# Moving the making of h two sequences ahead, and other tasks, in the attention loop of an adaLN transformer block

## The chip, the cores and the metric

One NeuronCore of one Trainium2 chip runs the whole block; the other cores are idle. The metric is the device time of one launch in microseconds (us), taken three times. The profile comes from one more execution of the same program.

The engines named below are TensorE (PE in the profile, with its weight loads as PEld), VectorE (DVE), ScalarE (ACT), GpSimd (POOL) and SyncE (SP), which here only issues DMAs. Each engine runs its own list of instructions strictly in order. The lists meet only at semaphores.

## The reference

There are 8 sequences of 512 tokens with 256 channels. For each sequence the reference computes, with a modulation `mod` made from a small condition vector:

```python
h = _layernorm(x) * (1 + ca) + sa
x = x + ga * attention(h)          # ga kept at least 0.25 away from zero
h = _layernorm(x) * (1 + cb) + sb
x = x + gb * ffn(h)

# attention: 16 heads of 16 content and 16 rope channels
kv_latent = h @ w_kv_down
k = concat(kv_latent @ w_kv_up_k, rope(h @ w_k_rope))
q = concat(h @ w_q_down @ w_q_up, rope(h @ w_q_rope))
out = softmax(q k^T * scale) @ (kv_latent @ w_kv_up_v) @ w_out

# ffn: W1, W3: 1024 x 256, a Walsh-Hadamard transform of hidden, W2: 256 x 1024
out = fwht(silu(h @ W1.T) * (h @ W3.T)) @ W2.T
```

Everything is float32. The kernel keeps this precision in TensorE by splitting an operand into a high part in `float32r` and the rest (`_hi` and `_lo`), and by three products of those parts.

## The kernel before

**Staging.** The attention of the 8 sequences runs in one software pipeline, the feed-forward part behind it. The pipeline has nine bodies of 16 steps. The first one (`FIRST`, k.b = -1) opens it. In the body of sequence b (`SECOND` for b = 0, `MIDDLE` for 1 to 6, `LAST` for 7) a step is one tile of 128 keys for a group of four heads. While the scores of sequence b are made, exponentiated and multiplied with v, the operands of sequence b + 1 are made by the tasks of the table `TASKS` (lines 190 to 196). Each task has a step, a name and the condition under which a body has it.

**A step on TensorE.** For j = 0 to 3 there is a max tile (L618: scores of 128 queries, six steps ahead, of which only the row maximum is wanted) and a score tile (L626: keys by queries, with the maxima subtracted in the product). Between the third max tile and the third score tile stand the step's tasks and then `prob_v` of the step before (L535: probabilities by v). In the body `FIRST` there are no score tiles; a filler product (L644) follows each max tile.

**The banks.** Max tiles turn through three banks of PSUM, score tiles through three others. Max tile n waits until VectorE has reduced the tile that was in its bank before (L617, normally tile n - 3; `long_steps = (3, 11)` turns the order round once at steps 3 and 11). Score tile n waits for the exponential of tile n - 3 (L625). All tasks share one bank (`MISC`): each waits until the task before it has been read (`bank_read`).

**VectorE.** It takes the maximum of each max tile (L979, four in a step). Between them, at fixed places (s, j), it does the other work: at j = 3, ahead of the fourth reduction, whatever the step's task left to it (`read_task`): three operations of the task `kvrope` (L1001, L1002 and L1008: cosine product, sine product, low part of the latent), the low part of a q or k product (L1022), the gated output of a task `out` (L923); the layer norm's statistics (L854, L863) and reciprocals of the softmax sums (L916) at the places in `NORMALISE_AT` and behind it; and in the body `SECOND`, at the head of steps 0 to 3, the four small operations of `guarded_gates` (L894 to L900).

**ScalarE.** Four exponentials in a step (L767), ahead of the third one at j = 2 the copy out of the step's task, and the parts of h: `modulate` (L705) reads a task `hT` and `h_hi_part` (L710) rounds it.

**GpSimd.** In the order of its own `body`: copies of the rope rows into the stacks (L1116, each 48 partitions by 4096), v (L1138), `h_lo` (L1093), the rope sums (L1153 to L1157), the normalised x (L1084, L1087), attention's output onto x (L1109).

**h.** A task `hT0` or `hT1` transposes normalised x on TensorE (L515, four transposes); `modulate`, `h_hi_part` and `h_lo_parts` make h from it. Before the change body b makes h of sequence b + 1 in its steps 0 and 1, and the first user is `kvrope` in step 3. `y_gated`, the gated output, lies in the memory of `h_raw`.

Of the kernel before, what the change touches and what calls it, by code (L numbers as in the profile page):

```python
# [30 lines left out]
def adaln_block(nc, x_in, first_in, wmod, wq_in, wb_in, w1t, w3t, w2t, trig_in, hada_in, out):  # L31
# [6 lines left out]
    P = 128  # L38
# [33 lines left out]
    with ctx:  # L72
# [117 lines left out]
        TASKS = [  # L190
# [5 lines left out]
        ]  # L196
        FIRST, SECOND = ("ln", "nxt"), ("cur", "ln", "nxt")
        MIDDLE, LAST = ("prev", "cur", "ln", "nxt"), ("prev", "cur", "ln", "ffn")

        FIRST_BANKS = {  # L200
            "hT0": (SCB, []), "hT1": (SCB + 1, []), "kvrope": (SCB + 2, []), "q0": (MISC, [(mod_sb, 2)]),
            "k0": (SCB, [(h_ready, 1)]), "v0": (MISC, [(lo_done, 1)]), "q1": (SCB + 2, [(kv_lo_done, 1), (rope_mul, 2)]),
            "k1": (PVB, [(w_hi_done, 2), (wq_lo_done, 1)]), "v1": (SCB, [(lo_done, 2)]), "maxT0": (MISC, [(v_evac, 1)]),
        }

        class Body:

# [36 lines left out]
        def task_before(k, name):  # L244

            sequence = {"prev": k.b - 1, "cur": k.b, "nxt": k.b + 1, "ln": k.b + 1, "ffn": 0}
            here = [(t[1], sequence[t[2]]) for t in k.tasks]
# [6 lines left out]
            before = [t for t in TASKS if t[2] in kinds][-1]  # L254
# [1007 lines left out]
```

## Time and profile before

| what | value |
|---|---|
| median of 3 runs | 803.62 us (803.61, 803.62, 805.72) |
| the profiled execution's own time | 803.13 us |
| its span, first to last instruction | 801.3 us |
| PE busy | 784.0 us, 98% |
| DVE busy | 519.2 us, 65% |
| ACT busy | 442.9 us, 55% |
| POOL busy | 385.7 us, 48% |
| share of PE in the chain that ended last | 90% |

The profiled execution took 0.49 us less than the median. Its span leaves 1.8 us outside the first and last instruction. A busy share says how long an engine had an instruction in it, not how fast it went: a matmul that streams 512 columns is listed with about 0.4 us although another one follows every 0.235 us, so a pause of 0.1 or 0.3 us between two of them hides inside PE's busy time and is seen only from the starts. In the timeline a row is one instruction, or several of one kind after each other (x4 is four of them), with the start of the first and the time from there to the end of the last.

### The profile page before, as it was taken

Reading aid. Unit: us, or ns where it says so; the run is one execution under the profiler, and the core shown is the slowest. Engines: PE = TensorE matmul, PEld = TensorE weight load, DVE = VectorE, ACT = ScalarE, POOL = GpSimd, SP = SyncE. Lnnn points to the kernel's source line nnn. Section 1 sums busy time; section 2 is a strip of 40 time slices with the busy share of each in tenths; the row PEclk is TensorE's granted clock in tenths of the full one; section 3 lists DMA queues with packets and bytes.
Section 4 is the critical chain, followed back from the end, with each engine's and each line's share of the span. In section 5 each row is a group of like instructions: output and inputs, shape, how many; then the busy total and the mean of one; then the engine's idle time right before and its main releaser. Section 6 shows DMA issues by size and latency. Waiting matters only on the chain.

```text
span 801.3 us, 12395 instructions
## 1 busy us (share of the span) xinstructions
PE 784.0 (98%) x4260; PEld 538.7 (67%) x4260; DVE 519.2 (65%) x929; ACT 442.9 (55%) x853; POOL 385.7 (48%) x298
## 2 busy tenths in 40 slices
PE   7999999999999999999999999999999999999997
PEld 4655555655655655655655654579888898988987
DVE  6798878778778778778778775673433425343242
ACT  3267677577677677677677686742413224242331
POOL 3574664764764764764764741463341422334111
PEclk9899999999999999999999999999999999999999
DMA  5702423323323223223223234001010101101010
GB/s 188 195 5 90 102 68 115 78 68 116 76 68 119 73 68 118 74 68 94 71 68 97 69 89 166 19 16 40 2 34 0 33 0 33 33 0 33 0 33 27
DMA packets 44976, 52.99 MB, mean 66 GB/s; under 512 B 14328, under 2 KB 26424, under 8 KB 44928
## 3 DMA queue, kind: packets, MB, share of 16 engines
q1 hardware_dynamic: 43648, 51.75, 21.8%
q10 hardware_dynamic: 1280, 0.62, 0.3%
q8 instruction: 26, 0.43, 0.2%
q14 instruction: 22, 0.18, 0.1%
HBM read 16.39 MB, written 4.47 MB: 26 GB/s over the span
## 4 chain that ended last, share of the span: by engine, by line
PE 90%; DVE 5%; DMA 2%; POOL 1%; ACT 1%; SPq 1%; issue 0%; POOLq 0%; DVEq 0%; ACTq 0%
PE ps L509 29%; PE ps L626 17%; PE ps L535 15%; PE ps L618 14%; PE ps L690 11%; DVE maxima L979 2%; PE ps L515 2%; DMA w_raw<-w2t 1%; DVE rope_s L1002 1%; DVE trig L1001 1%; DVE kv L1008 1%; DMA stack<-parts 0%; PE ps L554 0%; PE ps L575 0%; DMA x<-x_in 0%
## 5 line engine op out<-in xcount | busy, mean ns | idle before, releaser
L979 DVE TENSOR_REDUCE maxima<-ps 128x1 f32<-128x512 f32 x512 | 319.7, 681 | 73.1 <-PE ps L618 72.7
L767 ACT ACTIVATE probs<-ps 128x512 f32<-128x512 f32 x512 | 271.9, 607 | 110.6 <-PE ps L626 110.5
L626 PE MATMUL ps<-stack 97*128 97x512 f32 x512 | 215.0, 424 | 1.1 <-ACT probs L767 1.1
L618 PE MATMUL ps<-stack 96*128 96x512 f32 x512 | 207.8, 406 | 3.9 <-DVE maxima L979 2.2
L626 PEld LDWEIGHTS ps<-stack 97*128 97x128 f32 x512 | 96.2, 189 | 127.4 <-ACT probs L767 75.0
L535 PE MATMUL ps<-probs,v_ones 128*32 128x512 f32 x1024 | 136.4, 605 | 0.0
L825 ACT ACTIVATE silu_sb<-ps 128x512 f32<-128x512 f32 x64 | 38.3, 598 | 161.9 <-PE ps L509 161.9
L1116 POOL CAST stack<-rope_rows 48x4096 fp32r<-48x4096 f32 (+1 forms) x32 | 113.3, 3552 | 18.2 <-DMA rope_rows<-r_hi 18.0
L618 PEld LDWEIGHTS ps<-stack 96*128 96x128 f32 x512 | 97.8, 191 | 29.7 <-DVE maxima L979 11.3
L1038 DVE TENSOR_TENSOR hid<-ps,silu_sb 128x512 f32<-128x512 f32 x64 | 44.2, 690 | 97.2 <-PE ps L509 90.2
L509 PE MATMUL ps<-h_hi,w_hi 128*128 128x512 f32 x256 | 80.9, 397 | 0.0
L509 PE MATMUL ps<-h_hi,w_lo 128*128 128x512 f32 x256 | 80.4, 395 | 0.0
L509 PE MATMUL ps<-h_lo,w_hi 128*128 128x512 f32 x256 | 80.2, 394 | 0.0
L1093 POOL TENSOR_TENSOR h_lo<-h_raw,h_hi 128x512 fp32r<-128x512 f32 x30 | 38.8, 1304 | 82.4 <-ACT h_hi L710 82.1
L690 PE MATMUL ps<-w_lo,hid_hi 128*128 128x256 f32 x256 | 72.4, 283 | 0.0
L690 PE MATMUL ps<-w_hi,hid_lo 128*128 128x256 f32 x256 | 72.4, 283 | 0.0
L690 PE MATMUL ps<-w_hi,hid_hi 128*128 128x256 f32 x256 | 72.4, 283 | 0.0
L1210 POOL TENSOR_TENSOR x<-x,h_raw 128x256 f32 (+1 forms) x32 | 22.6, 736 | 77.1 <-DVE h_raw L1063 77.1
L509 PEld LDWEIGHTS ps<-h_lo,w_hi 128*128 128x128 f32 x256 | 48.3, 189 | 11.3
L509 PEld LDWEIGHTS ps<-h_hi,w_lo 128*128 128x128 f32 x256 | 48.2, 188 | 11.2
L1063 DVE TENSOR_TENSOR h_raw<-ps,gate_now 128x256 f32<-128x256 f32 x32 | 11.5, 419 | 67.5 <-PE ps L690 67.5
L509 PEld LDWEIGHTS ps<-h_hi,w_hi 128*128 128x128 f32 x256 | 47.1, 189 | 10.6 <-issue 0.8
(122 smaller groups left out, 982.6 us busy)
## 6 DMA issues: line engine op xcount, KB each, us to landing
stack<-parts SPq DMA_DIRECT2D x190, 128.0 KB, 2.7
x<-x_in SPq DMA_DIRECT2D x8, 512.0 KB, 4.0
attn<-pv_sb SPq DMA_DIRECT2D x32, 128.0 KB
inv<-inv_dram SPq DMA_DIRECT2D x16, 256.0 KB
out<-x SPq DMA_DIRECT2D x7, 512.0 KB, 3.1
gate_now<-gates_dram SPq DMA_DIRECT2D x16, 128.0 KB, 3.7
wmod_sb<-wmod SPq DMA_DIRECT2D x1, 1024.0 KB, 8.1
w_raw<-w2t SPq DMA_DIRECT2D x1, 1024.0 KB, 5.8
```

What stands on the lines that cost most here:

```text
L509: last = nc.tensor.matmul(dst, a, b, start=start and i == 0, stop=i == n_terms - 1)
L535: last = nc.tensor.matmul(ps[2 * HD * j:2 * HD * (j + 1), PVB, :], v_ones[:, pt, J * pg + j, :, :].rearrange("p d o -> p (d o)"), probs[:, ...
L618: nc.tensor.matmul(ps[:, MAXB + max_turn[at], :], stack[mg][0:MROW, 0, j, qt * P:(qt + 1) * P], stack[mg][0:MROW, 1, j, :], start=True, st ...
L626: nc.tensor.matmul(ps[:, SCB + sc_turn[at], :], stack[g][0:MROW + 1, 1, j, kt * P:(kt + 1) * P], stack[g][0:MROW + 1, 0, j, :], start=True ...
L690: last = nc.tensor.matmul(ps[:, OB + t, 0:D], h[:, m, rows], w[:, m, :], start=m == 0 and i == 0, stop=m == HT - 1 and i == 2)
L767: nc.scalar.activation(probs[:, s % 2, j, :], ps[:, SCB + sc_turn[J * s + j], :], ACT.Exp, scale=SCALE).then_inc(exp_done, 1)
L825: nc.scalar.activation(silu_sb[:, m % 2, :], ps[:, GB + m % 2, :], ACT.Silu).then_inc(silu_done, 1)
L979: nc.vector.tensor_reduce(out=maxima[mg % 2][:, TT * j + qt:TT * j + qt + 1], in_=ps[:, MAXB + max_turn[at], :], axis=AX.X, op=ALU.max).th ...
L1038: nc.vector.tensor_tensor(hid[:, m % 2, :], ps[:, UB + m % 2, :], silu_sb[:, m % 2, :], ALU.mult).then_inc(hid_done, 1)
L1093: nc.gpsimd.tensor_tensor(h_lo[:, i, :], h_raw[:, i, :], h_hi[:, i, :].bitcast(f32), ALU.subtract).then_inc(h_lo_done, 1)
L1116: nc.gpsimd.tensor_copy(stack[g][0:3 * HD, :, 0:heads, :], rope_rows.bitcast(f32).rearrange("p a (o s) -> p a o s", o=1).to_broadcast([3 * ...
L1210: nc.gpsimd.tensor_tensor(here, here, y_gated[:, t, :], ALU.add).then_inc(res_done, 1)
```

## The change

- The task table becomes three: `OPENING` for the first body, `STEADY` for the bodies of sequences 0 to 6, `CLOSING` for the last. A task now has a place in its step too: at the head, at the block (the only place before), or at the end.
- A task `hT` of body b now belongs to sequence b + 2. It stands in steps 12 and 15; h of sequence 1 is made at the end of the opening body's step 15. The last body has no such task. Sequence 0's own h keeps its place, under the names `in0` and `in1`.
- In a steady body q0 moves from step 4 to 1, q1 from 8 to 7, k1 from 9 to 8, v0 from 7 to 9, out1 from 12 to 13, v1 from step 13 to the head of step 15. A q task now waits for both halves of h.
- VectorE's three operations on `kvrope` are set apart: the first stays in step 3 at j = 3, the second goes to step 4 before the reduction of j = 0, the third to step 4 before that of j = 2.
- Layer norm statistics move from steps 7 and 8 to steps 0 and 6, their aggregation from step 11 to 8, one reciprocal from (2, 0) to (2, 2), the other from (11, 2) to (10, 2).
- `guarded_gates` moves from the heads of steps 0 to 3 to those of steps 10 to 13 of sequence 0's body.
- `y_gated` gets memory of its own, the gates' operands lie in it, and the reserve that the program keeps for dynamic DMAs is set to 2048.
- GpSimd's and ScalarE's lists follow: h_hi and h_lo of one half at step 13, of the other at the head of the next body; the wait for the rows of ones comes later in the opening body.

```diff
-        y_gated = h_raw[:, :, :].rearrange("p a (t d) -> p (a t) d", d=D)
+        y_gated = sb("y_gated", [P, TT, D])[:, :, :]
-        gate_in, gate_row, gate_sign = inv[0:B, 0, :], inv[0:B, 1, :], attn[0:B, 0, :]
+        gate_in, gate_sign = (y_gated[0:B, 2 * i:2 * i + 2, :].rearrange("p t d -> p (t d)") for i in range(2))
...
+        OPENING = [
...
+            (15, AT_END, "hT0", "ln"), (15, AT_END, "hT1", "ln"),
         ]
...
+        STEADY = [
+            (1, AT_BLOCK, "q0", "nxt"), (2, AT_BLOCK, "maxT1", "cur"), (3, AT_BLOCK, "kvrope", "nxt"),
...
+            (14, AT_BLOCK, "maxT0", "nxt"), (15, AT_HEAD, "v1", "nxt"), (15, AT_BLOCK, "hT1", "ln"),
+        ]
...
-        NORMALISE_AT = [(7, 0), (7, 2), (8, 0), (8, 2), (11, 0)]
+        NORMALISE_AT = {(0, 2): (0, 1), (6, 2): (2, 3), (8, 2): (TT,)}
+        NORMALISE_FIRST = {(7, 0): (0,), (7, 2): (1,), (8, 0): (2,), (8, 2): (3,), (11, 0): (TT,)}
...
                 elif name[0] == "q":
+                    wait(pe, h_hi_done, DT * (k.b + 2))
+                    wait(pe, h_lo_done, DT * (k.b + 2))
...
                     if k.kinds == FIRST and s == 4:
                         pe.wait_ge(wq_lo_done, 1)
-                    if k.kinds == FIRST and s == 5:
                         pe.wait_ge(wb_lo_done, 1)
...
+                    for name in k.at(s, AT_END):
+                        task(k, name)
...
-                        if s in (1, 2) and j == 0 and k.kinds != FIRST:
-                            h_hi_part(k.b + 1, s - 1)
+                        if (s, j) == (0, 0) and k.kinds != FIRST:
+                            h_hi_part(k.b + 1, 1)
+                        if (s, j) == (13, 0) and k.ln and k.kinds != FIRST:
+                            h_hi_part(k.b + 2, 0)
...
+                    for name in k.at(s, AT_END):
+                        read_task(k, name)
+                if k.kinds == FIRST:
+                    h_hi_part(k.b + 2, 0)
...
-                    if k.kinds == SECOND and s < 4:
-                        guarded_gates(s)
+                    if k.kinds == SECOND and s in (10, 11, 12, 13):
+                        guarded_gates(s - 10)
...
                     for j in range(J):
+                        if (s, j) == (2, 2) and k.prev:
+                            invert_sums(k.b - 1, 1)
+                        if k.nxt and k.cur and s == 4 and j in (0, 2):
+                            read_kvrope(k, 1 if j == 0 else 2)
...
-                        if (s, j) == (2, 0) and k.prev:
-                            invert_sums(k.b - 1, 1)
-                        if (s, j) == (11, 2) and k.cur:
+                        if (s, j) == (10, 2) and k.cur:
                             invert_sums(k.b, 0)
...
+            def read_kvrope(k, piece):
+                bank = k.bank("kvrope")
+                turned = rope_c[0:PART, :]
+                if piece == 0:
...
+                    nc.vector.tensor_tensor(turned, ps[LAT:LAT + PART, bank, :], trig[LAT:LAT + PART, :], ALU.mult).then_inc(rope_mul, 1)
+                elif piece == 1:
+                    nc.vector.tensor_tensor(rope_s[:, :], ps[LAT + PART:P, bank, :], trig[LAT + PART:P, :], ALU.mult).then_inc(rope_mul, 1)
...
+                else:
+                    wait(dve, kv_hi_done, k.b + 2)
+                    nc.vector.tensor_tensor(kv[LAT:P, :], ps[0:LAT, bank, :], kv[0:LAT, :].bitcast(f32), ALU.subtract).then_inc(kv_lo_done, 1)
...
                 if k.cur:
+                    h_lo_parts(k.b + 1, (1,))
+                    copy_rope(k.b, NG - 1, k.prev)
                     copy_v(k.b, NG - 1, k.prev)
-                    copy_rope(k.b, NG - 1, k.prev)
-                if k.kinds != FIRST:
-                    h_lo_parts(k.b + 1)
...
                 if k.prev:
-                    for i in range(2):
-                        add_attention(k.b - 1, i)
+                    add_attention(k.b - 1, 0)
                 if k.nxt:
                     copy_rope(k.b + 1, 2, k.cur)
+                if k.prev:
+                    add_attention(k.b - 1, 1)
+                if k.cur:
+                    normalise_attn(k.b, 0)
+                if k.ln and k.kinds != FIRST:
+                    h_lo_parts(k.b + 2, (0,))
...
-    nc = bacc.Bacc("TRN2", target_bir_lowering=False, num_devices=1)
+    nc = bacc.Bacc("TRN2", target_bir_lowering=False, num_devices=1, dynamic_dma_scratch_size=2048)
```

Three places where the lists of instructions differ follow. Line numbers are those of the kernel that the rows belong to.

VectorE around the task `kvrope` of a steady sequence. TENSOR_REDUCE is the maximum of a max tile, RECIPROCAL the inverse of softmax sums, `trig`, `rope_s` and `kv` the three operations on `kvrope`, `parts` the low part of a q or k product. Before:

```order
L916 RECIPROCAL sums<-sums 128x32
L979 TENSOR_REDUCE maxima<-ps 128x1 x6
L1001 TENSOR_TENSOR trig<-ps,trig 32x512
L1002 TENSOR_TENSOR rope_s<-ps,trig 32x512
L1008 TENSOR_TENSOR kv<-ps,kv 64x512
L979 TENSOR_REDUCE maxima<-ps 128x1 x4
L1022 TENSOR_TENSOR parts<-ps,parts 128x512
```

Now:

```order
L948 RECIPROCAL sums<-sums 128x32
L1012 TENSOR_REDUCE maxima<-ps 128x1 x5
L1023 TENSOR_TENSOR trig<-ps,trig 32x512
L1012 TENSOR_REDUCE maxima<-ps 128x1
L1025 TENSOR_TENSOR rope_s<-ps,trig 32x512
L1012 TENSOR_REDUCE maxima<-ps 128x1 x2
L1031 TENSOR_TENSOR kv<-ps,kv 64x512
L1012 TENSOR_REDUCE maxima<-ps 128x1 x5
L1062 TENSOR_TENSOR parts<-ps,parts 128x512
```

One and two reductions now stand between the three operations, and the reductions behind the third run to step 5's low part, since step 4 has no task any more.

ScalarE where the opening body ends and sequence 0's begins: `neg_max` is the last read of the opening body's step 14, ACT_TABLE_LOAD fetches the table of the exponential. Before:

```order
L806 ACTIVATE neg_max<-ps 16x128
L808 DMA stack<-neg_max 1x16x128
L767 ACT_TABLE_LOAD
L767 ACTIVATE probs<-ps 128x512 x2
L705 ACTIVATE h_raw<-ps,mod_t 128x512
L767 ACTIVATE probs<-ps 128x512 x2
L710 CAST h_hi<-h_raw 128x512
```

Now:

```order
L838 ACTIVATE neg_max<-ps 16x128
L840 DMA stack<-neg_max 1x16x128
L732 ACTIVATE h_raw<-ps,mod_t 128x512 x2
L737 CAST h_hi<-h_raw 128x512 x2
L799 ACT_TABLE_LOAD
L799 ACTIVATE probs<-ps 128x512 x6
L829 CAST parts<-ps 128x512
```

The four operations on h, and behind them the table load, now stand ahead of the first exponential.

VectorE in steps 10 to 13 of sequence 0's body in the changed kernel; the four operations on `y_gated` are `guarded_gates`, one at the head of each step:

```order
L926 TENSOR_SCALAR y_gated<-y_gated 8x512
L1012 TENSOR_REDUCE maxima0<-ps 128x1 x3
L948 RECIPROCAL sums<-sums 128x32
L1012 TENSOR_REDUCE maxima0<-ps 128x1
L928 TENSOR_SCALAR y_gated<-y_gated 8x512
L1012 TENSOR_REDUCE maxima0<-ps 128x1 x4
L930 TENSOR_TENSOR y_gated<-y_gated 8x512
L1012 TENSOR_REDUCE maxima0<-ps 128x1 x4
L932 SCALAR_TENSOR_TENSOR y_gated<-y_gated 8x512
```

and GpSimd's list for the same stretch, from the two rope copies of sequence 1 on:

```order
L1156 CAST stack<-rope_rows 48x4096 x2
L1115 TENSOR_TENSOR var_eps<-mean_var,eps_c 128x4
L1117 TENSOR_TENSOR rstd<-var_eps,half_c 128x4
L1124 TENSOR_TENSOR xn<-x,mean_var 128x512
L1127 TENSOR_TENSOR xn<-xn,rstd 128x512
L1124 TENSOR_TENSOR xn<-x,mean_var 128x512
L1127 TENSOR_TENSOR xn<-xn,rstd 128x512
L1156 CAST stack<-rope_rows 48x4096
L1138 TENSOR_TENSOR attn<-attn,inv 128x512
L1133 TENSOR_TENSOR h_lo<-h_raw,h_hi 128x512
```

Before, the four gate operations stood among the reductions of steps 0 to 3. The last CAST is the copy of the third group's rope rows, which waits for the last score tile of step 11 (`copy_rope(k.b + 1, 2, ...)`: `sc_full` at 3 x 16 tiles).

## Rows read from the trace of the kernel before

**Rows 1.** The page: engines' busy time; the chain that ended last, by engine

```profile
PE 784.0 (98%) x4260; PEld 538.7 (67%) x4260; DVE 519.2 (65%) x929; ACT 442.9 (55%) x853; POOL 385.7 (48%) x298
PE 90%; DVE 5%; DMA 2%; POOL 1%; ACT 1%; SPq 1%; issue 0%; POOLq 0%; DVEq 0%; ACTq 0%
```

**Rows 2.** Timeline, PE, score and max tiles: start, us, engine, line, operation

```profile
100.34 0.40 PE L626 MATMUL ps<-stack 97*128 97x512 f32 x1
...
220.18 0.40 PE L626 MATMUL ps<-stack 97*128 97x512 f32 x1
...
276.23 0.40 PE L618 MATMUL ps<-stack 96*128 96x512 f32 x1
...
276.94 0.39 PE L626 MATMUL ps<-stack 97*128 97x512 f32 x1
...
280.01 0.40 PE L626 MATMUL ps<-stack 97*128 97x512 f32 x1
...
459.85 0.39 PE L626 MATMUL ps<-stack 97*128 97x512 f32 x1
...
466.86 0.40 PE L626 MATMUL ps<-stack 97*128 97x512 f32 x1
```

**Rows 3.** Timeline, DVE, step 15 of sequence 3

```profile
276.67 2.48 DVE L979 TENSOR_REDUCE maxima<-ps 128x1 f32<-128x512 f32 x4 [0.70 <-PE ps L618]
```

**Rows 4.** Timeline, PE, steps 3 and 4 of sequence 3

```profile
234.14 0.40 PE L618 MATMUL ps<-stack 96*128 96x512 f32 x1
...
235.88 0.50 PE L618 MATMUL ps<-stack 96*128 96x512 f32 x1 [0.17 <-DVE maxima L979]
236.22 0.63 PE L509 MATMUL ps<-h_hi,wq_hi 128*128 128x512 f32 x2
236.68 0.62 PE L509 MATMUL ps<-h_hi,wq_lo 128*128 128x512 f32 x2
```

**Rows 5.** Timeline, DVE, steps 3 and 4 of sequence 3

```profile
232.98 0.69 DVE L1001 TENSOR_TENSOR trig<-ps,trig 32x512 f32<-32x512 f32 x1 [0.39 <-PE ps L554]
233.69 0.69 DVE L1002 TENSOR_TENSOR rope_s<-ps,trig 32x512 f32<-32x512 f32 x1
234.42 0.68 DVE L1008 TENSOR_TENSOR kv<-ps,kv 64x512 fp32r<-64x512 f32 x1
235.13 2.48 DVE L979 TENSOR_REDUCE maxima<-ps 128x1 f32<-128x512 f32 x4
```

**Rows 6.** Timeline, PE, end of the opening body, starts of sequence 0's steps

```profile
42.08 0.39 PE L644 MATMUL ps<-h_hi,wkr_hi 128*128 128x512 f32 x1
...
43.86 0.60 PE L515 MATMUL ps<-first,xn 128*128 128x128 f32 x4
...
49.71 0.40 PE L626 MATMUL ps<-stack 97*128 97x512 f32 x1
...
62.97 0.40 PE L626 MATMUL ps<-stack 97*128 97x512 f32 x1
```

**Rows 7.** Timeline, ACT, the same stretch

```profile
40.52 1.28 ACT L767 ACT_TABLE_LOAD   x1 [0.61 <-ACT neg_max L806]
...
44.64 0.78 ACT L705 ACTIVATE h_raw<-ps,mod_t 128x512 f32<-128x512 f32 x1 [0.35 <-PE ps L515]
...
46.28 0.61 ACT L710 CAST h_hi<-h_raw 128x512 fp32r<-128x512 f32 x1
```

**Rows 8.** Timeline, DVE, gate operations in steps 0 and 2 of sequence 0

```profile
43.40 0.97 DVE L894 TENSOR_SCALAR inv<-inv 8x512 f32<-8x512 f32 x1
...
50.05 1.31 DVE L898 TENSOR_TENSOR inv<-inv,attn 8x512 f32<-8x512 f32 x1
```

**Rows 9.** Timeline, POOL, the same stretch

```profile
40.49 3.60 POOL L1116 CAST stack<-rope_rows 48x4096 fp32r<-48x4096 f32 x1
...
47.03 3.79 POOL L1116 CAST stack<-rope_rows 48x4096 fp32r<-48x4096 f32 x1
50.79 2.96 POOL L1093 TENSOR_TENSOR h_lo<-h_raw,h_hi 128x512 fp32r<-128x512 f32 x2
```

More of the change, by code:

```diff
@@ L200, in adaln_block, with tasks_of @@
+        CLOSING = [
+            (2, AT_BLOCK, "maxT1", "cur"), (6, AT_BLOCK, "maxT2", "cur"), (7, AT_BLOCK, "fw0", "ffn"),
+            (8, AT_BLOCK, "fw1", "ffn"), (9, AT_BLOCK, "fw2", "ffn"), (10, AT_BLOCK, "maxT3", "cur"),
+            (11, AT_BLOCK, "out0", "prev"), (12, AT_BLOCK, "out1", "prev"), (13, AT_BLOCK, "fw3", "ffn"),
+        ]
+        def tasks_of(kinds):
+            return [t for t in {FIRST: OPENING, LAST: CLOSING}.get(kinds, STEADY) if t[3] in kinds]
         FIRST_BANKS = {
-            "hT0": (SCB, []), "hT1": (SCB + 1, []), "kvrope": (SCB + 2, []), "q0": (MISC, [(mod_sb, 2)]),
+            "in0": (SCB, []), "in1": (SCB + 1, []), "kvrope": (SCB + 2, []), "q0": (MISC, [(mod_sb, 2)]),
@@ L211, in __init__, with at @@
                 self.prev, self.cur, self.nxt, self.ffn = (k in kinds for k in ("prev", "cur", "nxt", "ffn"))
+                self.ln = "ln" in kinds
                 self.normalised = normalised or (b + 2, 0)
-                self.tasks = [t for t in TASKS if t[2] in kinds]
+                self.tasks = tasks_of(kinds)
             def bank(self, name):
                 return FIRST_BANKS[name][0] if self.kinds == FIRST else MISC
-            def at(self, step):
-                return [t[1] for t in self.tasks if t[0] == step]
+            def at(self, step, place):
+                return [t[2] for t in self.tasks if t[0:2] == (step, place)]
             def used(self, name):
-                uses = lambda kinds: sum(t[2] in kinds for t in TASKS)
-                here = [t[1] for t in self.tasks].index(name)
+                uses = lambda kinds: len(tasks_of(kinds))
+                here = [t[2] for t in self.tasks].index(name)
                 if self.kinds == FIRST:
@@ L244, in task_before @@
         def task_before(k, name):
-            sequence = {"prev": k.b - 1, "cur": k.b, "nxt": k.b + 1, "ln": k.b + 1, "ffn": 0}
-            here = [(t[1], sequence[t[2]]) for t in k.tasks]
+            sequence = {"prev": k.b - 1, "cur": k.b, "nxt": k.b + 1, "ln": k.b + 2, "open": 0, "ffn": 0}
+            here = [(t[2], sequence[t[3]]) for t in k.tasks]
             at = [t[0] for t in here].index(name)
@@ L253, in task_before @@
             kinds = {SECOND: FIRST, MIDDLE: SECOND, LAST: MIDDLE}[k.kinds]
-            before = [t for t in TASKS if t[2] in kinds][-1]
-            return before[1], sequence[before[2]] - 1
+            before = tasks_of(kinds)[-1]
+            return before[2], k.b + 1 if before[3] == "ln" else sequence[before[3]] - 1
         def on(engine, body):
@@ L544, in task @@
                 n = int(name[-1]) if name[-1].isdigit() else 0
-                if name[:2] == "hT":
-                    wait(pe, xn_done, 2 * (k.b + 2))
+                if name[:2] in ("in", "hT"):
+                    wait(pe, xn_done, 2 if name[:2] == "in" else 2 * (k.b + 3))
                     last = transposed(bank, n)
@@ L949, in body @@
                             reduce_max(*max_at(k, s), j)
-                        if k.nxt and (s, j) in NORMALISE_AT:
-                            t = NORMALISE_AT.index((s, j))
+                        for t in (NORMALISE_FIRST if k.kinds == FIRST else NORMALISE_AT).get((s, j), ()) if k.nxt else ():
                             if t == 0 and k.kinds == FIRST:
@@ L984, in read_task @@
                 n = int(name[-1]) if name[-1].isdigit() else 0
-                if name == "hT1" and k.kinds == FIRST:
+                if name == "in1":
                     dve.wait_ge(mod_sb, 2)
@@ L1088, in normalise, with h_lo_parts @@
                                             rstd[:, tiles].rearrange("p (t o) -> p t o", o=1).to_broadcast([P, 2, D]), ALU.mult).then_inc(xn_done, 1)
-            def h_lo_parts(n):
-                for i in range(DT):
+            def h_lo_parts(n, which=range(DT)):
+                for i in which:
                     wait(pool, h_hi_done, DT * n + i + 1)
```

105 lines of the change are left out of this document (57 added, 48 removed), and 5 rows, old and new, of the table TASKS.

## The prediction

> **What bounds the kernel now.** I read the page's busy shares and the chain first. PE is busy for 98% of the span and is 90% of the chain [rows 1]; no engine can take much off this kernel unless PE's own pauses go. Then I read the starts of PE's matmuls, since a short pause hides inside its busy time. A step without a task and without a pause takes 280.01 - 276.94 = 3.07 us, and its fourth max tile starts 0.48 us ahead of the next step's first (276.23 against 276.71, the score tile's 276.94 less 0.235) [rows 2]. So from the step's first max tile at 0 the others start at 0.47, 0.94 and 2.60, and the block of tasks stands at 1.18. VectorE starts on a max tile 0.44 us after PE did (276.23 to 276.67) and, when it has several, one each (2.48 - 0.68)/3 = 0.60 us [rows 2, 3].
>
> In a steady sequence I found one pause. The three operations on `kvrope` run from 232.98 without a break, so the reduction of step 3's fourth max tile (on PE at 234.14) starts only at 235.13, and the max tile that needs its bank starts at 235.88, 0.75 us after that reduction's start. It could have started at 234.14 + 3 x 0.47 = 235.55. The next matmul follows 0.34 us later, not 0.235. The pause is 0.33 + 0.10 = 0.43 us in a sequence of 280.01 - 220.18 = 59.83 us [rows 2, 4, 5]. Sequence 0 is rougher: from its step 2 to its step 5 it takes 62.97 - 49.71 = 13.26 us [rows 6], where plain steps with the tasks kvrope, q0 (six products of 0.233, 1.40 us [rows 4]; kvrope has six too) and a max transpose (0.11 us, estimated from step lengths) make 3 x 3.07 + 2.91 = 12.12. The 1.14 us too much come from the gate operations and the same three kvrope operations.
>
> **The change, part by part.** PE's list keeps every product. What moves is where its waits end.
>
> *The kvrope operations set apart (sequences 0 to 6).* The first still runs in PE's block of step 3. The fourth max tile of step 3 is on PE at 234.14, so its reduction starts at 234.58, with VectorE idle ahead of it. Then come, in the new order: second operation 235.28, reductions 235.99 and 236.59, third operation 237.29, reductions 238.00 (third tile of step 4) and 238.60 (fourth). I put 0.70 us before each operation and 0.71 behind it, as the three stand apart now (233.69 - 232.98, 235.13 - 234.42) [rows 5]. Step 4 has lost q0, so PE gets to step 5 after 3.07 us: its second max tile could start at 234.14 + 0.47 + 3.07 + 0.47 = 238.15, but its bank is free at 238.00 + 0.75 = 238.75. That is 0.60, the restart costs 0.10, the third tile then waits for 238.60 + 0.75 = 239.35 instead of 239.33 and pays 0.10 again: 0.82 us in step 5 where step 4 had 0.43. The split lets VectorE idle for 0.9 us before step 3's fourth tile and puts 1.4 us of work into the one step that has no task to cover it. If every operation took only the 0.60 of a reduction, the same sum gives 0.4; I keep 0.4 to 0.9 and take 0.82, since that spacing stands in the rows of these very operations.
> For sequences 1 to 6: each 59.83 - 0.43 + 0.82 = 60.22, together 361.3, against 459.85 - 100.34 = 359.5 now [rows 2]: **+1.8 us** (-1 to +2.5).
>
> *The start of sequence 0.* The eight transposes of hT0 and hT1 now follow the filler of 42.08 at about 42.4; ScalarE can read the first 0.78 us after its start (43.86 to 44.64), at 43.2. It does two modulations (0.78 each) and two casts (0.61 each), which overlap by about 0.1, until 45.7; before, these lay between the exponentials [rows 6, 7]. Then comes the table load, 1.28 us, which at 40.52 was free because ScalarE had nothing to do [rows 7]. The first exponential starts at 47.0 and ends at 47.6 (it is as long as such a cast). The fourth score tile needs its bank and starts at 47.65, step 1's first max tile at 48.0, q0 at 49.2. GpSimd's h_lo, 1.3 to 1.5 us a half (2.96 for two [rows 9]), starts on the first half at 45.2 and is through at 48.2, so q0 does not wait. Step 2's first score tile is at 48.0 + 3.07 + 1.40 + 0.24 = 52.7, where it was at 49.71: +3.0. If the table load slipped ahead it would be 51.4; if GpSimd waited, 53.5.
>
> *The rest of sequence 0.* It was 100.34 - 49.71 = 50.63 us. Off: q0 1.40, and the 1.14 above. On: hT0 and hT1, which cost 7.01 - 2 x 3.07 = 0.87 in the last sequence's steps 0 and 1 [rows 2], the 0.82, and the gates. Without these it is 49.8.
>
> *The gates in steps 10 to 13.* GpSimd matters here. The gate product took 1.31 us from 50.05, and GpSimd's CAST ran from 47.03 to 50.82; the product ended 0.54 behind it. The first gate operation took 0.97 from 43.40, a CAST ran until 44.09, and it ended 0.28 behind [rows 8, 9]. Both were held until the copy ended, though no semaphore joins them. Now the product stands at the head of step 12. Let that step's first max tile start at 0. VectorE comes to the product at -0.47 + 0.44 + 0.60 = 0.57. GpSimd's third rope copy waits for step 11's last score tile (-0.24) and starts 0.44 later, at 0.2: first, by about 0.35 us. It lasts 3.6 [rows 9], so the product ends at 3.8 + 0.54 = 4.3, and the first reduction of step 12 starts then. The fourth max tile needs that bank: 4.3 + 0.75 = 5.05 instead of 2.60 + 0.44 (hT0) = 3.04. That is 2.0, restart 0.1, and three more tiles at VectorE's 0.60 instead of 0.47: 2.5 us. The first gate operation, in step 10, meets GpSimd's row of normalising operations, and with the reciprocal, now in step 10 too, costs 0 to 0.8; I take 0.6. The other two meet gaps. Together 3.1 us (0.2 to 3.9).
> The Trainium skill, SBUF — State Buffer, Who interferes with whom, says that a VectorE instruction with two SBUF inputs contends with a GpSimd instruction that reads SBUF, and that the second to come is blocked for the whole of the other. By that rule the product waits for all that is left of the copy, as above; by the 1.31 us alone one would add 0.6 and come to 807.2. Both ends of rows 8 and 9 agree with the rule.
>
> So sequence 1 starts at 52.7 + 49.8 + 3.1 = 105.6 instead of 100.34: **+5.2 us**.
>
> *The last sequence* loses two tasks: **-0.9 us**. VectorE has 4 x 0.60 in a 3.07 us step, so nothing takes their place. Everything behind is released by this sequence's steps and moves along.
>
> *At nothing:* the statistics in steps 0 and 6 (0.7 us in a step where VectorE idles 3.07 - 2.40 = 0.67); the reciprocal in step 2; v1, hT1 and h's second half across the border of two sequences (ScalarE's cast about 0.7 us into step 0, GpSimd 1.5 more, q0 only at 3.07 + 1.18 = 4.25: 2 us of cover); q0 of the opening waiting for wb_lo (0 to 0.3, hidden since the first max tile waits for DMAs, as does the later wait for the ones, which frees GpSimd earlier); SP, whose loads keep their releasers; the smaller reserve for dynamic DMAs (DMA is 2% of the chain [rows 1]).
>
> **The sum.** +5.2 + 1.8 - 0.9 = +6.1. The profiled execution took 803.13 us, so it becomes 809.2; on the median 803.62, which lies 0.5 above, **809.7 us**. What these runs can tell from no change is about 0.3%, 2.4 us: 801.2 to 806.0.
>
> **Rivals.**
> 1. *The gates aren't held.* The 0.35 us by which the copy comes first is small; if VectorE is first, GpSimd waits 0.6 and nobody sees it. Then the gates cost 0.2: 809.7 - 2.9 = **806.8**. For it: the margin. Against: any lag of VectorE after step 10 widens it.
> 2. *The split does what it says* (the other side, not slower). If VectorE passes steps 4 and 5 without holding a bank, because its operations start during the reduction ahead, the 0.82 goes seven times: 809.7 - 5.7 = **804.0**, no change. The bank decides: the third reduction of step 4 has to start by 238.15 - 0.75 = 237.40, 0.6 us before my 238.00. For it: with 0.60 throughout it starts at 237.58. Against: the spacings of rows 5.
> 3. *Both:* **801.1**, faster by 0.3%.
> 4. *GpSimd late for q0.* Its list now ends with v's copies after v1, in step 15, and q0 waits for it in step 1. With 3 us of delay, 1 more than the cover, it costs 1.0 seven times: **817**. Against: GpSimd is busy for 48% only [rows 1].
>
> **Chances.** Forecast 0.50, with its own range 808 to 811.5; rival 1 0.16; rival 2 0.15; rival 3 0.07, half of it beyond the 0.3%; rival 4 0.04; anything else 0.08, half faster, half no change. Slower 0.50 + 0.16 + 0.04 = 0.70; within 0.3% 0.15 + 0.03 + 0.04 = 0.22; faster 0.08. A range from 803.0, which takes rival 2 in, to 812.0 leaves out rivals 3 and 4 and little more.
>
> **What would show it.** In the changed profile: steady sequences of 60.2 us, with the second max tile of step 5 late by 0.6 us and released by a reduction (wrong if step 5 has no pause, or under 0.3). Sequence 0's first exponential near 47.0, right behind the table load, and its fourth score tile near 47.65. In step 12 the gate product taking over 3 us beside GpSimd's CAST, and a pause of over 2 us on PE ahead of the fourth max tile. Sequence 1 starting near 105.6. The last sequence's steps 0 and 1 at 3.07 each. If sequence 1 starts before 103 or the steady sequences take 59.4, the forecast falls.

## The result and the profile after

| what | before | changed |
|---|---|---|
| median, beside each other | 803.71 us (6 runs) | 812.58 us (6 runs, 809.82 to 813.8) |
| ratio | 1 | 1.0101, interval 1.0081 to 1.0121 |
| the profiled execution's own time | 803.13 us | 812.89 us |
| its span | 801.3 us | 811.0 us |
| sequence 0, from its first score tile to sequence 1's | 57.60 us | 65.86 us |
| sequences 1 to 6, together | 359.5 us | 361.6 us |

The change makes the kernel slower by 1.0%: +8.9 us on the medians where +6.1 was forecast. 812.58 us lies 2.9 us above the predicted time and 0.6 us beyond the upper end of its range. The profiled executions lie 9.7 us apart by their spans. I cut both at the first score tile of each sequence. Up to sequence 0 the changed one is 0.1 us later; sequence 0 costs +8.26, sequences 1 to 6 +2.1, the last one and all behind it -0.77. So the question is sequence 0. The first score tiles that bound it, and that of the last sequence, on PE: first in the kernel before (its sequence 1 and last sequence start at 100.34 and 459.85 [rows 2]), then in the changed one:

```profile
42.73 0.40 PE L626 MATMUL ps<-stack 97*128 97x512 f32 x1
```

```profile
42.83 0.40 PE L648 MATMUL ps<-stack 97*128 97x512 f32 x1
...
108.69 0.40 PE L648 MATMUL ps<-stack 97*128 97x512 f32 x1
...
470.31 0.40 PE L648 MATMUL ps<-stack 97*128 97x512 f32 x1
```

The page of the changed kernel, for [rows 1]: busy times, the clock that TensorE was granted, the chain by engine, and two groups of VectorE and PE.

```profile
PE 786.8 (97%) x4260; PEld 538.2 (66%) x4260; DVE 527.3 (65%) x929; ACT 446.5 (55%) x853; POOL 384.3 (47%) x298
...
PEclk9899999999999999999999999999999999999999
...
PE 88%; DVE 5%; DMA 2%; ACT 1%; POOL 1%; SPq 1%; issue 1%; POOLq 0%; ACTq 0%; DVEq 0%
...
L1012 DVE TENSOR_REDUCE maxima<-ps 128x1 f32<-128x512 f32 x512 | 319.7, 682 | 75.6 <-PE ps L640 74.5
...
L640 PE MATMUL ps<-stack 96*128 96x512 f32 x512 | 208.3, 407 | 8.4 <-DVE maxima L1012 6.7
```

PE's busy time rose by 2.8 us with the same 4260 matmuls, DVE's by 8.1 with the same 929 instructions. Something took longer, nothing was added. The page can say no more: 6.7 us of PE's idle time lies ahead of max tiles that a reduction released, and the slices are too coarse for the rest.

Timeline of PE in the changed kernel, the first two steps of sequence 0 (L534 are the transposes of h, L640 is a max tile, L648 a score tile, L528 a product of q0, L556 the product with v), and ScalarE beside it, for [rows 6, 7]:

```profile
41.72 1.04 PE L534 MATMUL ps<-first,xn 128*128 128x128 f32 x8
...
43.76 0.39 PE L648 MATMUL ps<-stack 97*128 97x512 f32 x1
43.99 0.40 PE L640 MATMUL ps<-stack 96*128 96x512 f32 x1
46.93 0.50 PE L648 MATMUL ps<-stack 97*128 97x512 f32 x1 [2.54 <-ACT probs L799]
...
48.25 0.39 PE L640 MATMUL ps<-stack 96*128 96x512 f32 x1
48.48 0.73 PE L528 MATMUL ps<-h_hi,wq_hi 128*128 128x512 f32 x2
49.01 1.05 PE L528 MATMUL ps<-h_hi,wq_lo 128*128 128x512 f32 x2
49.87 1.05 PE L528 MATMUL ps<-h_lo,wq_hi 128*128 128x512 f32 x2
50.85 1.74 PE L556 MATMUL ps<-probs,v_ones 128*32 128x512 f32 x8
...
53.57 0.39 PE L648 MATMUL ps<-stack 97*128 97x512 f32 x1
...
42.50 1.45 ACT L732 ACTIVATE h_raw<-ps,mod_t 128x512 f32<-128x512 f32 x2 [3.18 <-PE ps L534]
43.84 1.13 ACT L737 CAST h_hi<-h_raw 128x512 fp32r<-128x512 f32 x2
44.99 1.28 ACT L799 ACT_TABLE_LOAD   x1
46.28 3.04 ACT L799 ACTIVATE probs<-ps 128x512 f32<-128x512 f32 x6
```

The pause of 2.54 us stands behind four operations on h and a table load, as foretold. What was not foretold are the lengths behind it: two products take 0.62 us in [rows 4] and 1.05 here.

Stretches of the changed kernel with the granted clock: start and end, busy us of PE, PEld, DVE, ACT, POOL, then the clock (1.00 is 2.4 GHz, 0.50 is 1.2 GHz), DMA share, GB/s.

```profile
42.80:48.80 6.00, 3.46 (x15) 2.31 (x14) 4.33 (x9) 5.97 (x11) 4.27 (x3) 1.00 0.00 0
48.90:52.20 3.30, 3.30 (x13) 1.20 (x12) 1.19 (x3) 1.01 (x2) 2.35 (x2) 0.50 0.00 0
52.30:56.00 3.70, 3.70 (x22) 1.98 (x19) 2.57 (x5) 2.17 (x5) 0.00 (x0) 1.00 0.00 0
92.00:96.50 4.50, 1.37 (x8) 0.48 (x3) 4.50 (x4) 1.46 (x3) 2.78 (x2) 1.00 0.65 171
96.60:100.00 3.40, 3.40 (x14) 1.64 (x13) 3.40 (x6) 2.26 (x4) 1.52 (x1) 0.50 0.04 7
```

Twice in sequence 0 TensorE runs at 1.2 GHz for 3.4 us, each time soon after a pause of over 2 us: 1.7 us lost in each. The kernel before has no such stretch in its sequence 0.

Timelines of VectorE, GpSimd and PE in steps 11 to 13, for [rows 8, 9] (L930 is the gate product, L1156 the rope copy, L1138 the first normalising operation):

```profile
87.63 2.69 DVE L1012 TENSOR_REDUCE maxima<-ps 128x1 f32<-128x512 f32 x4
90.23 5.09 DVE L930 TENSOR_TENSOR y_gated<-y_gated 8x512 f32<-8x512 f32 x1
95.25 2.47 DVE L1012 TENSOR_REDUCE maxima<-ps 128x1 f32<-128x512 f32 x4
...
89.97 3.59 POOL L1156 CAST stack<-rope_rows 48x4096 fp32r<-48x4096 f32 x1 [4.29 <-PE ps L648]
93.53 1.25 POOL L1138 TENSOR_TENSOR attn<-attn,inv 128x512 f32<-128x512 f32 x1
...
95.98 0.50 PE L640 MATMUL ps<-stack 96*128 96x512 f32 x1 [3.13 <-DVE maxima L1012]
```

The product starts on VectorE 0.26 us after the CAST began, and ends at 95.32. That is 0.54 after the *second* GpSimd operation (94.78), not after the CAST (93.56). Step 12 takes 7.26 us and step 13 4.38; where the product stands elsewhere they take 3.51 and 3.15 (below).

### The profile page after: what moved, and what is told of

Its sections match the earlier page's. It is cut to its first block, busy times and chain, and to the rows that moved or that the text cites. A ratio compares the mean times of both kernels' runs of the same rounds, so it can differ in the third digit from the quotient of the medians.

```text
span 811.0 us, 12411 instructions
## 1 busy us (share of the span) xinstructions
PE 786.8 (97%) x4260; PEld 538.2 (66%) x4260; DVE 527.3 (65%) x929; ACT 446.5 (55%) x853; POOL 384.3 (47%) x298
## 3 DMA queue, kind: packets, MB, share of 16 engines
HBM read 16.39 MB, written 4.47 MB: 26 GB/s over the span
## 4 chain that ended last, share of the span: by engine, by line
PE 88%; DVE 5%; DMA 2%; ACT 1%; POOL 1%; SPq 1%; issue 1%; POOLq 0%; ACTq 0%; DVEq 0%
PE ps L528 28%; PE ps L648 16%; PE ps L556 15%; PE ps L640 14%; PE ps L717 11%; DVE maxima L1012 2%; PE ps L534 2%; PE ps L669 1%; DMA wmod_sb<-wmod 1%; DMA w_raw<-w2t 1%; DVE rope_s L1025 1%; DVE kv L1031 1%; DVE y_gated L930 1%; DMA stack<-parts 1%; PE ps L575 0%
## 5 line engine op out<-in xcount | busy, mean ns | idle before, releaser
L648 PE MATMUL ps<-stack 97*128 97x512 f32 x512 | 215.7, 425 | 3.7 <-ACT probs L799 3.7
L640 PE MATMUL ps<-stack 96*128 96x512 f32 x512 | 208.3, 407 | 8.4 <-DVE maxima L1012 6.7
L648 PEld LDWEIGHTS ps<-stack 97*128 97x128 f32 x512 | 96.6, 190 | 130.8 <-ACT probs L799 70.8
L556 PE MATMUL ps<-probs,v_ones 128*32 128x512 f32 x1024 | 137.5, 609 | 0.1
L1156 POOL CAST stack<-rope_rows 48x4096 fp32r<-48x4096 f32 (+1 forms) x32 | 113.4, 3546 | 20.5 <-DMA rope_rows<-r_hi 11.2
L640 PEld LDWEIGHTS ps<-stack 96*128 96x128 f32 x512 | 98.3, 192 | 33.9 <-DVE maxima L1012 15.7
L528 PE MATMUL ps<-h_hi,w_hi 128*128 128x512 f32 x256 | 80.9, 397 | 0.0
L528 PE MATMUL ps<-h_hi,w_lo 128*128 128x512 f32 x256 | 80.4, 395 | 0.0
L528 PE MATMUL ps<-h_lo,w_hi 128*128 128x512 f32 x256 | 80.2, 394 | 0.0
L1256 POOL TENSOR_TENSOR x<-x,y_gated 128x256 f32 (+1 forms) x32 | 22.6, 737 | 77.1 <-DVE y_gated L1103 77.1
L528 PEld LDWEIGHTS ps<-h_lo,w_hi 128*128 128x128 f32 x256 | 48.3, 188 | 11.3
L528 PEld LDWEIGHTS ps<-h_hi,w_lo 128*128 128x128 f32 x256 | 48.2, 188 | 11.2
L1103 DVE TENSOR_TENSOR y_gated<-ps,gate_now 128x256 f32<-128x256 f32 x32 | 11.5, 419 | 67.5 <-PE ps L717 67.5
L528 PEld LDWEIGHTS ps<-h_hi,w_hi 128*128 128x128 f32 x256 | 47.1, 189 | 10.6 <-issue 0.8
```

Source lines behind the costliest of these rows:

```text
L528: last = nc.tensor.matmul(dst, a, b, start=start and i == 0, stop=i == n_terms - 1)
L556: last = nc.tensor.matmul(ps[2 * HD * j:2 * HD * (j + 1), PVB, :], v_ones[:, pt, J * pg + j, :, :].rearrange("p d o -> p (d o)"), probs[:, ...
L640: nc.tensor.matmul(ps[:, MAXB + max_turn[at], :], stack[mg][0:MROW, 0, j, qt * P:(qt + 1) * P], stack[mg][0:MROW, 1, j, :], start=True, st ...
L648: nc.tensor.matmul(ps[:, SCB + sc_turn[at], :], stack[g][0:MROW + 1, 1, j, kt * P:(kt + 1) * P], stack[g][0:MROW + 1, 0, j, :], start=True ...
L1156: nc.gpsimd.tensor_copy(stack[g][0:3 * HD, :, 0:heads, :], rope_rows.bitcast(f32).rearrange("p a (o s) -> p a o s", o=1).to_broadcast([3 * ...
L1256: nc.gpsimd.tensor_tensor(here, here, y_gated[:, t, :], ALU.add).then_inc(res_done, 1)
```

## The experiments

All but one start from the changed kernel. Times are medians, with the ratio to the kernel before run on the same chip (804.66, 804.28 and 805.7 us for the three groups of runs). The first four ran together, then `e5` to `e7`, then `e8` to `e11`.

**The table load.**

One exponential of a column that nothing reads stands ahead of the two modulations of h, so that the table is fetched there.

```diff
+        tiny = sb("tiny", [P, 1])
...
+                    if k.kinds == FIRST and s == 15:
+                        act.wait_ge(silu_c, 1)
+                        nc.scalar.activation(tiny[:, :], silu_ct[:, 0, 0:1], ACT.Exp)
```

> The changed kernel with one more instruction: a one-element exponential in ScalarE's list at the opening body's step 15, ahead of the two modulations of h, so that the exponential's table is fetched while ScalarE idles. Theory (the four operations on h and behind them the 1.28 us table load keep the first exponential back): the fourth score tile of sequence 0 starts 1.3 us earlier, near 45.6 in the profile. If the half clock that followed the 2.54 us pause goes with the pause, another 1.6 us go: 809.7 in all; if it stays, 811.3. Rival (the exponentials wait for score tiles or h, not for the table): no change, 812.6.

Measured: 812.82 us (4 runs), ratio 1.0107 (1.0080 to 1.0133). Its profile, ScalarE and then PE:

```profile
41.63 1.28 ACT L768 ACT_TABLE_LOAD   x1 [0.61 <-ACT neg_max L842]
...
44.21 1.45 ACT L733 ACTIVATE h_raw<-ps,mod_t 128x512 f32<-128x512 f32 x2 [1.08 <-PE ps L535]
...
47.23 0.50 PE L649 MATMUL ps<-stack 97*128 97x512 f32 x1 [1.11 <-ACT probs L803]
```

The load lies in ScalarE's idle time and the pause is 1.11 instead of 2.54 us, 1.43 less for a load of 1.28: the load was on the path with its whole length. Sequence 0 takes 62.01 us, but the median shows no gain. Its opening ended 1.7 us later in this profile, so the run left open whether the gain is real; it was repeated below.

**The three kvrope operations together again.** 

```diff
+        LATER = {}
...
-                        if k.nxt and k.cur and s == 4 and j in (0, 2):
-                            read_kvrope(k, 1 if j == 0 else 2)
+                        if k.nxt and k.cur and s == 4 and j in LATER:
+                            read_kvrope(k, LATER[j])
...
-                    for piece in range(3 if k.kinds == FIRST else 1):
+                    for piece in range(3 if k.kinds == FIRST else 3):
```

> The changed kernel with the three VectorE operations on kvrope together again in step 3 at j = 3; everything else of the change stays. Theory (the split puts two operations into the one step that has no task, 0.9 us of pause in steps 4 and 5): the pause becomes the 0.43 us of the kernel before, in step 4; a steady sequence takes 59.8 instead of 60.27, seven times, 809.4. Rival (the longer steady sequence comes from q0's new wait for both halves of h, or from v1 and hT1 in step 15): stays at 60.27, 812.6.

Measured: 810.36 us, ratio 1.0068 (1.0044 to 1.0092). The steady sequences take 59.80 to 59.85 us, in the changed kernel 60.23 to 60.30. The pause of 0.43 us is back in step 4 and that in step 5 is gone (step 5 takes 3.54 instead of 4.43, step 4 3.50 instead of 3.06). The split costs 0.45 us a sequence, and the rest of the new step table costs a steady sequence nothing against 59.83 before.

**The gate operations at steps 10, 11, 14 and 15.**

```diff
-                    if k.kinds == SECOND and s in (10, 11, 12, 13):
-                        guarded_gates(s - 10)
+                    if k.kinds == SECOND and s in (10, 11, 14, 15):
+                        guarded_gates((10, 11, 14, 15).index(s))
```

> The changed kernel with the third and fourth gate operation at the heads of steps 14 and 15 of sequence 0's body instead of 12 and 13; GpSimd is idle in steps 14 and most of 15. Theory (the product was held by GpSimd's CAST and by the operation that followed it without a gap): the product takes 0.55 to 0.7 us instead of 5.09, steps 12 and 13 of sequence 0 take 3.5 and 3.1 instead of 7.3 and 4.4, the half clock behind them goes: 5.0 us less, 807.6. Rival (the operation is slow by itself, because its operands lie in the new buffer, or VectorE is simply overloaded there): 5 us again in step 14, 812.6.

Measured: 808.41 us, ratio 1.0051 (1.0029 to 1.0073). VectorE's timeline:

```profile
98.31 0.67 DVE L930 TENSOR_TENSOR y_gated<-y_gated 8x512 f32<-8x512 f32 x1
```

With no GpSimd operation beside it the product takes 0.67 us instead of 5.09. Steps 12 and 13 take 3.51 and 3.15 us, sequence 0 60.87 instead of 65.86: 5.0 us, and the slow clock near 97 is gone while that at 48.9 stays. The medians of the changed kernel and of this one lie 4.2 us apart, 0.8 less than these two profiles; the next profile shows that the hold does not have 5.09 us in every execution.

**Two kvrope operations in step 3, the third in step 4 at j = 2.** The same edit with other numbers:

```diff
+        LATER = {2: 2}
...
-                    for piece in range(3 if k.kinds == FIRST else 1):
+                    for piece in range(3 if k.kinds == FIRST else 2):
```

> The changed kernel with the first two operations on kvrope together in step 3 at j = 3, where VectorE idled 0.9 us, and the third in step 4 at j = 2. Theory: the second fits in ahead of step 3's fourth tile, the third tile of step 4 is reduced 0.7 us earlier than in the changed kernel, and no bank is late: a steady sequence takes 59.4 us instead of 60.27, 812.6 - 7 x 0.9 = 806.3. Rival (a sequence is longer for q0's waits or the tasks' new places): 60.27, 812.6. Rival (any split costs, since VectorE loses time at each change between the two kinds of operation): 59.8 or more, 809.4.

Measured: 807.15 us, ratio 1.0036 (1.0016 to 1.0056). Steady sequences take 59.40 us, 0.87 less than in the changed kernel and 0.43 less than before. VectorE's timeline in steps 3 to 5 of sequence 3:

```profile
242.13 0.69 DVE L1026 TENSOR_TENSOR rope_s<-ps,trig 32x512 f32<-32x512 f32 x1
243.01 1.89 DVE L1013 TENSOR_REDUCE maxima<-ps 128x1 f32<-128x512 f32 x3 [0.18 <-PE ps L641]
244.92 0.68 DVE L1032 TENSOR_TENSOR kv<-ps,kv 64x512 fp32r<-64x512 f32 x1
245.64 3.08 DVE L1013 TENSOR_REDUCE maxima<-ps 128x1 f32<-128x512 f32 x5
```

The second operation fits into VectorE's idle time in step 3 (a wait of 0.18 us is left behind it), so step 4 gets 0.7 us of extra work instead of 1.4, and neither step holds a bank. In this profile the gate product took 3.86 us, not 5.09:

```profile
91.89 3.86 DVE L931 TENSOR_TENSOR y_gated<-y_gated 8x512 f32<-8x512 f32 x1
...
91.62 3.59 POOL L1157 CAST stack<-rope_rows 48x4096 fp32r<-48x4096 f32 x1 [4.29 <-PE ps L649]
95.56 1.33 POOL L1139 TENSOR_TENSOR attn<-attn,inv 128x512 f32<-128x512 f32 x1 [0.34 <-DMA inv<-inv_dram]
```

Here the normalising operation waited for a DMA and began 0.35 us after the CAST's end; the product ended at 95.75, 0.54 after the CAST.

**All three edits at once.**

> The changed kernel with three edits together: the one-element exponential that fetches the table early, the first two kvrope operations in step 3 and the third in step 4 at j = 2, the third and fourth gate operation in steps 14 and 15. Theory (the three causes are apart and add up): sequence 0 takes 57 to 58 us (62.0 with the early table, less 3.9 for the gates, less 0.9), a steady sequence 59.4, the last one and what follows as in the changed kernel: a span near 797.5, a time near 799.5, 0.5% faster than the kernel before. Rival (some of what was taken away comes back in another wait, for example on h's low half in step 1 or on normalised x in step 12): 802 or more, no better than the kernel before.

Measured: 801.55 us (7 runs), ratio 0.9961 (0.9946 to 0.9976): faster than the kernel before. Sequence 0 takes 57.30 us, a steady one 59.34 to 59.51, both as expected. The time is 2 us above the expected 799.5: in this profile sequence 0 starts at 46.93 us, in that of the changed kernel at 42.83. Whether the early table load lengthens the opening is taken up below.

**Only GpSimd's order changed.** In sequence 0's body the third rope copy goes behind the normalising operation and h_lo; the gates stay in steps 10 to 13.

```diff
-                if k.nxt:
+                if k.nxt and k.kinds != SECOND:
                     copy_rope(k.b + 1, 2, k.cur)
...
                     h_lo_parts(k.b + 2, (0,))
+                if k.kinds == SECOND:
+                    copy_rope(k.b + 1, 2, k.cur)
```

> The changed kernel with the gate operations where it has them, in steps 10 to 13, but in sequence 0's body GpSimd's third rope copy stands behind the low half of h, so that it no longer runs beside the gate product of step 12. Theory (the product is held by whatever GpSimd runs, and only by that): the product takes 0.6 to 1.9 us instead of 5.09, the most if attention's normalising operation runs beside it; steps 12 and 13 take about 3.6 and 3.2 to 3.8; the half clock behind them goes; about 808. Rival (VectorE's own backlog at the head of step 12, whatever GpSimd does): 5 us again, 812.6.

Measured: 810.39 us (4 runs), ratio 1.0066 (1.0046 to 1.0087). VectorE and GpSimd:

```profile
93.49 0.67 DVE L930 TENSOR_TENSOR y_gated<-y_gated 8x512 f32<-8x512 f32 x1
...
96.99 0.98 DVE L932 SCALAR_TENSOR_TENSOR y_gated<-y_gated 8x512 f32<-8x512 f32 x1
...
96.15 1.28 POOL L1138 TENSOR_TENSOR attn<-attn,inv 128x512 f32<-128x512 f32 x1 [7.22 <-DMA inv<-inv_dram]
...
99.53 3.59 POOL L1156 CAST stack<-rope_rows 48x4096 fp32r<-48x4096 f32 x1
```

VectorE's list is that of the changed kernel, and the product is down from 5.09 to 0.67 us, steps 12 and 13 to 3.50 and 3.15. So it is the neighbour on GpSimd that holds it, not its place or its operands. The last gate operation, beside a normalising one now, ends 0.54 us behind it (97.97 and 97.43). The median is 2.4 us above the expected 808. This profile's first two steps were worse than the changed kernel's (6.8 us at 1.2 GHz from 48.3), which eats part of the gain; whether that holds for the other executions is not known.

**The kernel before with the small reserve for dynamic DMAs** (`dynamic_dma_scratch_size=2048`).

> The kernel before with nothing but the reserve for dynamic DMAs set to 2048, as in the change. Theory (all its DMAs are issued by SP and ScalarE and don't need it): no change, sequences of 59.83 us, and DMAs as long as before. Rival (issues wait for room): loads land later, PE waits for them in the opening, 1 us or more slower.

Measured: 804.84 us (10 runs), ratio 1.0007 (0.9994 to 1.0019); steady sequences as before, four of six at 59.82 to 59.84 us. It costs nothing that 0.2% could show.

**The table load again, four kernels side by side:** the changed kernel as it is and with the early table load (`e9`, `e10`), and the version with the gates and the kvrope edit without and with it (`e8`, `e11`).

> The changed kernel with two of the three edits: gate operations at steps 10, 11, 14, 15, and kvrope two and one; the table load stays in front of the first exponential. Theory (the terms of sequence 0 and of the steady sequences add): from the three edits together (801.6) it lacks the early table load, worth 1.4 us of pause and 1.4 us of half clock: 804.4, sequence 0 near 60.2 us with steps 0 and 1 at 4.7 and 6.0, steady sequences 59.4. Rival (the early load only shifts time into the opening): 801.5 to 802.5, with an opening that ends earlier by what sequence 0 gains.

> The changed kernel again, unedited, beside the next one on the same chip, to compare the two by their medians. Both theories: 811 to 813, sequence 0 near 65.9.

> The changed kernel with the table of the exponential fetched in the opening, again, now beside the unedited changed kernel. Theory (the pause of 2.5 us and the half clock behind it are real costs): 2.8 us below the unedited one, 4.2 if the gate product is also let go at the CAST's end. Rival (the opening gives it back: sequence 0 starts 1 to 2 us later with this edit): no more than 1 us below it, and the profile shows the first score tile of sequence 0 at 44.5 or later where the unedited one shows 43.

> All three edits again, beside the version without the early table load. Theory: 801.6, 2.8 us below that one. Rival: within 1 us of it.

| kernel | median, runs | ratio, interval | sequence 0 | its steps 0, 1, 12, 13 |
|---|---|---|---|---|
| the change as it is | 814.39, 6 | 1.0121, 1.0099 to 1.0143 | 63.02 | 4.68, 4.51, 6.05, 4.25 |
| with early table load | 811.32, 6 | 1.0075, 1.0048 to 1.0103 | 64.48 | 3.27, 6.22, 7.27, 4.23 |
| gates and kvrope | 804.44, 12 | 0.9990, 0.9976 to 1.0004 | 58.51 | 4.68, 4.50, 3.51, 3.15 |
| all three | 801.66, 9 | 0.9954, 0.9938 to 0.9969 | 57.30 | 3.26, 4.71, 3.53, 3.16 |

By the medians the early load is worth 3.1 us in one pair and 2.8 in the other, as expected. Only the second pair is clear of the noise: the intervals of the first touch, and the first group of runs, with 812.58 us for the changed kernel and 812.82 with the early load, shows no gain. So the gain is shown for the kernel with the other two edits, and likely for the changed kernel itself. The starts of sequence 0 can't decide it: they lie between 42.8 and 45.4 us in the seven profiles without the early load and between 43.5 and 46.9 in the four with it. The profiled execution of "gates and kvrope" is the fastest of its twelve, 800.49 us, and has no slow stretch in step 1; I had expected 6.0 us there. The profiles say more, and something else than I had thought. The change as it is now shows step 1 at 4.51 us: after the same pause of 2.54 us the clock stayed up. With the early load it fell, after a pause of 1.11:

```profile
48.14 0.50 PE L648 MATMUL ps<-stack 97*128 97x512 f32 x1 [2.54 <-ACT probs L799]
```

```profile
47.87 0.51 PE L649 MATMUL ps<-stack 97*128 97x512 f32 x1 [1.11 <-ACT probs L803]
```

(The first is the change as it is, the second the one with the early load.) Over all profiles with the pause of 2.5 us, the clock fell in step 1 in five of seven; with the pause of 1.1 us, in one of four; after the pause of 1.9 to 3.1 us that the held product makes, in six of six; with no pause in steps 11 to 14, in none of five. In the opening of every kernel, the one before included, there are one to three such stretches, in varying places. Each costs 1.7 us. So the profiled execution of the change, with both stretches and the product at 5.09 us, and this one of 811.08 us, with one stretch and the product at 3.87, are the same program 2.8 us apart in sequence 0.

## Why the forecast was right in kind and 2.8 us short

- *Verdict and place:* right. Slower; the loss in sequence 0, a smaller one in the steady sequences, a small gain in the last.
- *The kvrope split, 0.82 for 0.43:* right. Steady sequences 60.27 us (foretold 60.22). In part luck: the sum for sequences 1 to 6 took every one of them as 59.83 us before, but two took 60.00 and 60.18, so it let 0.5 us go without a reason. The changed kernel does not have it: all six take 60.23 to 60.30. PE's timeline in step 5 of sequence 3 has the second max tile released by a reduction:

```profile
247.46 0.39 PE L648 MATMUL ps<-stack 97*128 97x512 f32 x1
248.36 0.50 PE L640 MATMUL ps<-stack 96*128 96x512 f32 x1 [0.51 <-DVE maxima L1012]
```

  It should have started at 247.46 + 0.235 = 247.70 and is 0.66 us late (foretold: 0.60). Rival 2 fell by the spacing of 0.71 us of [rows 5], which stands here too, from the third operation to the reduction behind it:

```profile
246.90 0.68 DVE L1031 TENSOR_TENSOR kv<-ps,kv 64x512 fp32r<-64x512 f32 x1
247.61 1.89 DVE L1012 TENSOR_REDUCE maxima<-ps 128x1 f32<-128x512 f32 x3
```

- *The start of sequence 0:* right in its mechanism, and 0.7 us early: the first exponential starts at 46.28 (47.0), the fourth score tile at 46.93 (47.65). The transposes started at 41.72 where I had 42.4, and ScalarE began on h 0.78 us behind them as in [rows 6, 7], at 42.50 for 43.2; all between there and the score tile lasted as foretold. h_lo did not hold q0, so rival 4 fell.
- *Step 1, "step 2's first score tile at 52.7":* missed. It came at 53.57 in spite of the 0.7 us. The term that failed is the step's length, 3.07 + 1.40 = 4.47 from its first score tile to the next step's, which assumed the full clock behind the pause; it took 6.07 us, 1.6 more, at 1.2 GHz for 3.4 us. In the two profiles with the same pause and no fall of the clock it took 4.50 and 4.51.
- *The gates, "together 3.1 us":* the mechanism right, the size wrong. Rival 1 fell: the CAST was first, by 0.26 us where I had 0.35, and the hold was real. But the step "the product ends at 3.8 + 0.54" ended the hold with the CAST, as [rows 8, 9] show it; it went on over the next operation, +1.25 us. Behind the pause of 3.13 us that this made came the second slow stretch, 1.2 us in step 13 and the start of it in step 12. Steps 12 and 13 cost 3.75 + 1.23 = 5.0 us where the term for step 12 was 2.5. Where the product did end 0.54 behind the CAST and the slow clock came after step 12 or at its very end, with `e4` and `e1`, step 12 took 5.79 and 5.81 us, 2.3 more than 3.51: the term itself was sized well, and what it left out is the second operation and the clock. Steps 10 and 11 cost about 0.2 (step 11 took 3.29 us) where I had 0.6.
- *Sequence 1 at 105.6:* it started at 108.69. The 3.1 us are: start -0.7, step 1 +1.6, gates in steps 12 and 13 +2.5, steps 10 and 11 -0.4, all else +0.1.
- *Last sequence -0.9:* its steps 0 and 1 took 3.07 and 3.17 us, 0.77 less than the 7.01 before, where I had 3.07 each; with all behind it -0.77 too.
- *At nothing:* the small reserve, the statistics, reciprocals and the border of sequences: e2 leaves 59.83 for a steady sequence, the time before, with all of them in.

The range went far down, for rival 2, and only 2.3 us up: nothing in it had been set aside for a hold that outlasts the copy or for a slow clock, and each alone costs more than the 0.6 us by which it was missed.

**Open.** Why the product is let go between two GpSimd operations in some cases and not in others. In six profiles it stood beside the CAST in step 12: with 0.07 us or more between the CAST and its successor it took 3.86 or 3.87 us (three), with none it took 5.08 or 5.09 (three). But in the kernel before h_lo followed the CAST with none too, and the product ended 0.54 behind the CAST [rows 8, 9]. Whether that depends on the successor's operands was not tried. Open too is what makes the clock fall after one pause of 2.54 us and not after the next, so for step 1 the pause is only argued to be the cause of the slow stretch. In steps 12 and 13 the stretch went with the pause in every profile, also with `e6`, where only GpSimd's order differs.

## What to carry to other kernels

An operation on VectorE that touches only SBUF is best placed where GpSimd is idle, even when it is small: here one of 8 x 512 elements beside a 3.6 us copy that no semaphore ties to it cost 5 us in the profile, with the clock's share in it; look at the neighbour's timeline, not at the dependencies. When an engine's work is brought forward, look at what the list then puts directly ahead of its first critical instruction: a table load that was free cost its 1.28 us, and one dummy activation took it off the path again. Work that is set apart to relieve one step goes in portions of the idle time that each step has: two here and one there gained 0.43 us a sequence, one and two lost 0.4.

## What the runs showed of the hardware

- A VectorE operation with two SBUF operands that started beside a GpSimd operation ended 0.54 us after that one (products beside CASTs in three of the changed profiles and in the kernel before, the last gate operation beside a normalising one) or, in three profiles, after the next one; one with a single operand ended 0.28 us after it [rows 8, 9]. The Trainium skill, SBUF — State Buffer, Who interferes with whom, says that a VectorE instruction with two SBUF inputs contends with a GpSimd instruction that reads SBUF, and that the one that comes second is blocked for the whole of the other. The runs agree, and add that the hold can go on over the next GpSimd operation (5.09 us over what was left of 3.59, and 1.25).
- TensorE's clock fell to 1.2 GHz after pauses of 1.1 us in one profile of four and of 2.5 us in five of seven, and after the pause of 1.9 to 3.1 us behind the held product in six of six, for 3.4 us, twice 6.8. Such a pause can cost its own length and 1.7 us more.
